# The gates of the last eleven tiles multiplied on ScalarE in place of VectorE

**Profile.** One profiled execution on the slowest core, in us unless ns is written; L12 is line 12 of the kernel. 1 busy time (PEld: TensorE's weight loads), 2 busy tenths in 40 slices (PEclk: granted clock), 3 DMA queues, 4 the chain that ended last, 5 costly groups with the idle time before them and its releaser, 6 DMA issues.

```text
span 579.0 us, 7355 instructions
## 1 busy us (share of the span) xinstructions
PE 339.0 (59%) x2501; PEld 261.3 (45%) x2502; DVE 455.6 (79%) x1153; ACT 160.5 (28%) x241; POOL 184.2 (32%) x203
## 2 busy tenths in 40 slices
PE   2566867675667655686357867597667647615000
PEld 1334544444444434464235555487566646604000
DVE  2889799898899898877787668988895865673596
ACT  2233433333333333122122206044422413400000
POOL 3060302020202000200000177777777777710300
PEclk9999999565655575555555556575777567566555
DMA  8100000000000000030000110000101001100012
GB/s 223 67 1 1 1 1 1 0 1 0 0 0 1 0 0 1 1 23 10 1 1 0 31 12 9 9 9 9 9 9 10 8 8 10 11 3 2 1 25 49
DMA packets 21471, 8.04 MB, mean 14 GB/s; under 512 B 17493, under 2 KB 21045, under 8 KB 21173
## 3 DMA queue, kind: packets, MB, share of 16 engines
q1 hardware_dynamic: 17077, 6.13, 4.8%
q0 software_dynamic: 4352, 1.40, 2.9%
HBM read 5.75 MB, written 1.77 MB: 13 GB/s over the span
## 4 chain that ended last, share of the span: by engine, by line
DVE 42%; POOL 23%; PE 14%; issue 12%; ACT 5%; DMA 1%; SPq 1%; DVEq 1%; POOLq 0%; ACTq 0%
POOL room L604 21%; DVE room L1141 9%; DVE room L1142 8%; PE ps L993 2%; PE ps L801 2%; PE ps L957 2%; PE ps L899 2%; DVE y_all L391 2%; ACT L632 2%; PE ps L790 1%; DVE dense L1257 1%; PE ps L875 1%; DVE vb L1237 1%; DVE mx_a L1256 1%; POOL n1a L618 1%
## 5 line engine op out<-in xcount | busy, mean ns | idle before, releaser
L604 POOL DMA_INDIRECT room<-node_records,idx x136 | 137.7, 1012 | 133.3 <-DMA idx<-sorted_src 92.2
L1141 DVE TENSOR_TENSOR room<-room 128x128 f32<-128x128 f32 (+3 forms) x223 | 88.7, 398 | 5.4
L1142 DVE TENSOR_TENSOR room<-room 128x128 f32<-128x128 f32 (+3 forms) x223 | 88.0, 394 | 0.0
L801 PEld LDWEIGHTS ps<-w_sb,hh 128*128 128x128 f32 x256 | 58.6, 326 | 7.3 <-issue 5.2
L576 POOL TENSOR_SCALAR var<-var 128x4 f32<-128x4 f32 x8 | 4.5, 557 | 173.0 <-DVE var L1284 172.9
L801 PE MATMUL ps<-w_sb,hh 128*128 128x64 f32 x256 | 59.3, 413 | 0.0
L993 PE MATMUL ps<-room,dense 128*128 128x144 f32 x272 | 51.6, 362 | 11.5 <-DVE room L1518 11.5
L993 PEld LDWEIGHTS ps<-room,dense 128*128 128x128 f32 x272 | 48.5, 256 | 12.2 <-DVE room L1518 12.2
L875 PE MATMUL ps<-idn,dense 128*128 128x128 f32 x64 | 16.5, 409 | 44.5 <-ACT dense L669 44.5
L875 PEld LDWEIGHTS ps<-idn,dense 128*128 128x128 f32 x64 | 10.9, 207 | 51.5 <-issue 51.5
L735 ACT CAST dense<-room 128x2176 f32<-128x2176 bf16 x8 | 33.5, 4186 | 0.0
(11 more groups left out here) (292 smaller groups left out, 722.4 us busy)
## 6 DMA issues: line engine op xcount, KB each, us to landing
room<-node_records,idx POOLq DMA_INDIRECT x136, 2.4
room<-edges SPq DMA_DIRECT2D x2, 1024.0 KB, 7.9
x_sb<-x SPq DMA_DIRECT2D x1, 896.0 KB, 6.4
out<-t_sb SPq DMA_DIRECT2D x2, 352.0 KB, 3.2
node_records<-tab SPq DMA_DIRECT2D x1, 320.0 KB, 7.7
out<-t_sb SPq DMA_DIRECT2D x1, 320.0 KB, 2.9
w_sb<-w SPq DMA_DIRECT2D x1, 256.0 KB, 2.9
win<-w_in_t SPq DMA_DIRECT2D x1, 192.0 KB, 2.4
```

The costliest lines, as they stand in the source:

```text
L604: pool.indirect_dma_start(rec_all[:, g * CH + c, :], None, node_dram, bass.IndirectOffsetOnAxis(idx[:, g, c:c + 1], 0)).then_inc(rec_in[g] ...
L801: mm = nc.tensor.matmul(psZ[:, 2 * t + c, e % 2, :], hh[:, e % 2, c, t * P:(t + 1) * P], w2_sb[:, e * C:(e + 1) * C], start=False, stop=Tr ...
L1141: v.tensor_tensor(olo, lo, hi, first).then_inc(sort_step, 1)
L1142: v.tensor_tensor(ohi, lo, hi, second).then_inc(sort_step, 1)
```

**Timings so far.**

| what | value |
|---|---|
| time, median of 3 runs (577.62 to 582.91) | 582.87 us |
| profiled execution: its own time | 580.88 us |
| profiled execution: span | 579.0 us |
| VectorE busy | 455.6 us (79%) |
| ScalarE busy | 160.5 us (28%) |
| TensorE busy | 339.0 us (59%) |
| GpSimd busy | 184.2 us (32%) |

**Task.**

```python
def _forward(x, edge_index, W_gat, att_src, att_dst, b_gat, ln_gamma, ln_beta, W1, b1, W2, b2):
    ...
    scores = _layernorm(agg, ln_gamma, ln_beta).reshape(M, HEADS, NUM_EXPERTS).mean(1)
    scores = scores.reshape(Bc, Nc, NUM_EXPERTS)
    topk_s, topk_i = jax.lax.top_k(scores, TOP_K)
    w = jax.nn.softmax(topk_s, axis=-1)
    out = jnp.zeros_like(x)
    for ei in range(NUM_EXPERTS):
        g = jnp.where(topk_i == ei, w, 0.0).sum(-1)
        hh = jax.nn.gelu(x @ W1[ei] + b1[ei], approximate=False)
        out = out + g[..., None] * (hh @ W2[ei] + b2[ei])
    return out
...
x = x + _L0_conv_ref(_ln_c(x), ...)
t = _to_tokens(x)
t = t + _L0_ffn_ref(_ln_t(t), ...)
```

**Modification.** In `last_stage` VectorE signals `gates` once the gates and the experts' outputs are there. On ScalarE, `top_weights` waits for that signal and multiplies `y_all` by the gate for each of the last eleven tiles and each of the four experts: 44 activations (`Copy` with a per-partition scale) of 128x64, written in place, and a signal after the last. VectorE multiplies the first two parts as before; at the third it waits for ScalarE's signal, leaves the multiply out and does the three adds.

```diff
--- before.py
+++ after.py
@@ -294,7 +294,7 @@
         last_gap, last_e, fin_exp2, fin_e2, gates, out_done = (
             sem(n) for n in ("last_gap", "last_e", "fin_exp2", "fin_e2", "gates", "out_done"))
         out_ready = [sem(f"out_ready_{n}") for n in "abc"]
-        fin_var, fin_rs = sem("fin_var"), sem("fin_rs")
+        fin_var, fin_rs, gated_by_act = sem("fin_var"), sem("fin_rs"), sem("gated_by_act")
 
 
         bank_a, bank_b = ([ps[:, 2 * c + b, :] for c in range(2)] for b in range(2))
@@ -384,11 +384,12 @@
 
         OUT_PARTS = ((0, 11), (11, 21), (21, TILES))
 
-        def gated(lib, step, t0, t1):
+        def gated(lib, step, t0, t1, multiplied=False):
 
             tiles = slice(t0, t1)
             yv = y_all[:, tiles, :].rearrange("p t (e c) -> p t e c", e=EXPERTS)
-            step(lib.tensor_tensor(yv, yv, bcast(n4b[:, tiles, :], 3, C), ALU.mult))
+            if not multiplied:
+                step(lib.tensor_tensor(yv, yv, bcast(n4b[:, tiles, :], 3, C), ALU.mult))
             step(lib.tensor_tensor(yv[:, :, 0:2, :], yv[:, :, 0:2, :], yv[:, :, 2:4, :], ALU.add))
             step(lib.tensor_tensor(yv[:, :, 0, :], yv[:, :, 0, :], yv[:, :, 1, :], ALU.add))
             step(lib.tensor_tensor(t_sb[:, tiles, :], t_sb[:, tiles, :], yv[:, :, 0, :], ALU.add))
@@ -766,6 +767,12 @@
             def top_weights():
                 act.wait_ge(fin_exp2, 1)
                 nc.scalar.activation(n4b[:, :, :], n4b[:, :, :], ACT.Exp).then_inc(fin_e2, 1)
+                act.wait_ge(gates, 1)
+                for t in range(*OUT_PARTS[-1]):
+                    for e in range(EXPERTS):
+                        g = nc.scalar.activation(y_all[:, t, e * C:(e + 1) * C], y_all[:, t, e * C:(e + 1) * C], ACT.Copy,
+                                                 scale=n4b[:, t, e:e + 1])
+                g.then_inc(gated_by_act, 1)
 
             later_turns(act, turns, fused, top_weights)
 
@@ -1663,8 +1670,12 @@
                 step(v.tensor_tensor(n4b[:, :, :], n4b[:, :, :], bcast(n1a[:, :], 2, EXPERTS), ALU.mult))
 
                 dve.wait_ge(ffy_sb, UNITS + 1)
+                dve.sem_inc(gates, 1)
                 for part, (t0, t1) in enumerate(OUT_PARTS):
-                    gated(v, step, t0, t1)
+                    last = part == len(OUT_PARTS) - 1
+                    if last:
+                        dve.wait_ge(gated_by_act, 1)
+                    gated(v, step, t0, t1, last)
                     dve.sem_inc(out_ready[part], 1)
 
             later_turns(dve, turns, turn, last_stage)
```

**Estimate beforehand.** The prediction took VectorE's chain to the last store to bound the kernel: 3.09 us off for the multiply, an estimated 0.1 us on for signal and wait, 3.0 us less, giving 579.8 us (range 576.3 to 582.0).

**Outcome.** New time over old: 0.9941, so faster.

| what | before | changed |
|---|---|---|
| time, median of 19 runs each | 580.46 us (577.62 to 582.91) | 577.06 us (574.88 to 578.04) |
| profiled execution: its own time, span | 580.88 us, 579.0 us | 576.81 us, 574.9 us |
| from the start of the last gate operation to the end of the last add | 19.90 us | 16.92 us |

The changed kernel takes 0.9941 of the time before, with a 95% interval of 0.9929 to 0.9954: 3.4 us less (2.7 to 4.1). That is within 1%, and clear of the noise.

The account below looks back on a forecast made before the run.

Parts of the forecast that it names:

- What bounds the end: From 555.05 us to the last store: VectorE's multiplies and adds follow one another and bound the kernel; ScalarE has nothing.
- What leaves the path and what comes on to it: Last part on VectorE: a 3.09 us multiply leaves, one signal and one wait add 0.1 us; 3.0 us less.
- Whether ScalarE is in time: ScalarE's 44 multiplies, from 555.05 us: 0.22 us start to start, 9.7 us in all, ending 3.1 us before wanted.
- The other side: ScalarE's multiplies don't overlap and slow to 0.40 us each: 17.6 us, last adds begin at 572.7 us, kernel about 584.5 us.
- The time itself: Whole kernel: 579.8 us, range 576.3 to 582.0 us; within 1% given a chance of 0.84.

**Why the prediction was right.**

The main cause of the measured outcome: one VectorE multiply of 3.09 us stood on the chain of waits that ends the kernel, and ScalarE, idle there, now does it while VectorE works on the first two parts. With ScalarE writing its 44 products into a buffer that nobody reads and VectorE still multiplying those tiles itself, the kernel took 580.06 us, and the kernel before on the same chip 580.06 us (ratio 0.9982 to 1.0011): the gain was gone. With nobody multiplying those tiles, so that their output lacks the gates, it took 577.37 us, no less than the changed kernel's 577.06.

- **What bounds the end.** The prediction said that VectorE's operations follow each other from the gates to the last store, so that the last part's multiply is worth its full length. Right: from the last operation on the gates to the last add it was 19.90 us before and is 16.92 us in the changed kernel, and from there to the end of the span it is 4.4 and 4.3 us.
- **What leaves the path and what comes on to it.** The prediction took 3.09 us off and put 0.1 us on for a signal and a wait, 3.0 us in all. The traces give 2.98 us, with 0.15 us for the signal; leaving signals and ScalarE's work out saved only 0.14 us more in that stretch. The 3.4 us between the medians have an interval of 2.7 to 4.1 us, which holds 2.98.
- **Whether ScalarE is in time.** The prediction estimated 0.32 us for one of ScalarE's 44 multiplies, 0.22 us from start to start, 9.7 us for 44 and 3.1 us of slack. Measured: 0.332 us, 0.239 us, 10.61 us and 2.42 us. This term was some 9% too small, and it was harmless, since only its being below 12.98 us mattered. The estimate came from rows that read PSUM (128x128 in 0.368 us), and here the source is in SBUF; no run separates the two, so whether that is why it fell short stays open. The Trainium skill, "ScalarE: Activation LUTs", section "What ACT_TABLE_LOAD costs", gives 186 ns + 0.833 ns for each element of a row, about 93 ns more for a per-partition operand, and an overlap of about 93 ns back to back. By it, as an estimate, one is 332 ns and the pitch 239 ns; this case's trace agrees to the nanosecond. The same figures give 386 ns for the 128x128 row that reads PSUM, as an estimate, where the trace of the kernel before has 368 ns.
- **The other side.** The prediction's way to a slower kernel was ScalarE's missing its time, at 584.5 us. It did not happen, but the mechanism exists: with ScalarE's multiplies doubled to 88, VectorE stood still for 8.26 us and the kernel took 584.44 us. The lateness there came from twice the work and not, as the prediction had it, from slow multiplies: beside VectorE's work 44 took 10.61 us.
- **The time itself.** The prediction gave 579.8 us, and 577.06 us was measured, inside its range of 576.3 to 582.0. The step from before to after was sized rightly; the base was not (and 582.87 less 3.0 us is 579.9, a slip of 0.1 us). 582.87 us was the median of three runs, and 19 runs gave 580.46 us; from there 3.0 us lead to 577.5 us. That the time fell into the range says little: the range was 5.7 us wide, the 580.46 us of the kernel before lie in it too, and 579.8 us is nearer to that than to what was measured. What bears the mechanism out is the 2.98 us in the traces and the kernels in which the gain vanished or stayed.

**What to carry to other kernels.**

At the end of this kernel, where one engine worked alone through a chain, work moved to an idle engine was worth its full length on the chain less one signal (3.13 - 0.15 us), though the other engine needed 3.4 times as long (10.61 us against 3.09), because it ended before the result was wanted. In another kernel, write that down as a deadline, here 12.98 us, and price one instruction of the helper from start to start and not by its duration (0.239 us against 0.332): the duration would have said 14.6 us and a late end. Past the deadline every further microsecond was paid in full: with the multiplies doubled, ScalarE ended 8.07 us past its slack and the stretch grew by 8.10 us. So give the helper the part that is wanted last, and no more than fits.

**What the runs showed that had not been expected.**

The stretch ahead of the gates, which the edits leave alone, varies more than they bring. In the one profile of each kernel the last operation on the gates began at 554.73 us before, 553.67 us after, 554.36 us with both engines multiplying, 555.27 us with nobody multiplying and 551.91 us with ScalarE multiplying twice. That is why a single pair of spans (4.1 us apart) overstates the 2.98 us that the stretch itself shows. What makes the earlier stages vary, and whether the added instructions have a part in it, was not settled.

ScalarE and VectorE worked in the same buffer, `y_all`, for 10 us, in different columns, and neither was slowed: VectorE's first multiply took 3.09 us with ScalarE beside it and without. With ScalarE multiplying twice, its second 44 took 10.59 us, some 8 us of them with VectorE standing still, against 10.61 us beside a working VectorE.
